# Inverse norms of q and k: clip and power on GpSimd in place of logarithm, exponential and Newton steps

## The chip, the cores and the metric

The kernel runs on the 8 cores of one Trainium2 chip. Each core computes 4 of the 32 sequences and exchanges nothing with the others. The metric is the device time of the slowest core in microseconds. A core has five engines with queues of their own: TensorE (PE), VectorE (DVE), ScalarE (ACT), GpSimd (POOL) and SyncE (SP), which here only issues DMAs. They meet through semaphores.

## The reference, cut to what matters

x has 32 sequences of 256 tokens of 128 features. A first block (layer norm modulated by c, a gated linear recurrence along the tokens, layer norm, residual) is followed by two layers of local attention with 8 heads of 64 and a gated feed-forward part. In a layer, q and k are normalised head by head before the rotation:

```python
def l2norm(t):
    return t / jnp.clip(jnp.linalg.norm(t, axis=-1, keepdims=True), 1e-12)
...
qkv = h @ wqkv
q, k, v = jnp.split(qkv, 3, axis=-1)
q, k, v = (to_heads(q), to_heads(k), to_heads(v))
q = l2norm(q) * qs
k = l2norm(k) * ksc
q, k = rotary_xpos(q, k)
o = local_attention(q, k, v)
x = x + o @ wo
...
h = a * jax.nn.gelu(g, approximate=False)
x = x + h @ w2 + b2
```

A query sees the keys of its own window of 64 tokens and of the one before, at most 64 tokens back.

## The kernel before, in words

Everything is float32 and stays in SBUF from the first load to the last store. A **unit** is one layer of one sequence: units 0 to 3 are layer 1 of sequences 0 to 3, units 4 to 7 are layer 2. A unit's 256 tokens are two tiles of 128 (t = 0, 1). A step is named by what it makes, with its tile and its unit: `qk_ss1.3` is the sum of squares of tile 1 of unit 3.

The order of the work is written out by hand-over: `ORDER` holds, for each of PE, ACT, DVE and POOL, the list of its steps, and each engine issues its list strictly in that order. An entry of PE also names the PSUM bank (`@2`) and how many idle products run ahead of it (`+6`). Every step raises a semaphore of its own name, and a step waits for those that it reads. A step may stand in one engine's list in one unit and in another's in the next; the functions exist on both engines then.

**The opening** (steps b_...) handles the four sequences: row statistics (`b_stats`, `b_aggr`), their logarithm and exponential (`b_ln0`, `b_rstd0`, L605 to L613), normalised rows (`b_xn0`), transposition, modulation (`b_h`), two projections, three tanh steps (`b_tanh`, `b_gate`, and `b_dt` with `b_decay`, L629 to L648), the scan, then two norms along the features: a product with a matrix of 1/128 for the mean and one for the variance (`b_mean1`, `b_var1`, `b_mean2`, `b_var2`, L392 to L404), each with a logarithm and an exponential on ACT (`b_ln1`, `b_rstd1`, L614 to L623). `b_hB` writes a layer's input. ACT has one activation table active at a time; `table_exp` (natural logarithm and exponential) and `table_gelu` (gelu and tanh) load one.

**A unit**: `q_proj` and `v_proj` (L432, L440) project a tile. `qk_sq` on ACT squares q and k (128x1024). `qk_ss` on DVE (L923) sums the squares of each of 16 heads (8 of q, 8 of k), 128x16. Then the inverse norms, the object of the change:
- `qk_clip` (DVE, L929): the sums are held at 1e-24 or above.
- `qk_ln` and `qk_r` (ACT, L682 and L686): rn = exp(-0.5 ln(2^20 ss) + 10 ln 2).
- `qk_na`, `qk_nb`, `qk_nc` (DVE, L933 to L946): one refinement, in three instructions: nwt = ss rn; nwt = -0.5 nwt rn; rn = (nwt + 1.5) rn.
- `qk_n` (DVE, L948) scales q and k out of PSUM by rn, and frees the two banks of `q_proj`.

Then the rotation: `rot_u` by the cosine, `rot_w` by the sine in two halves, `rot` their sum (DVE L988 to L1012 or POOL L1140 to L1164); transposes of q and k and their copies `qT`, `kT`; scores `s_mm`; `s_max`, `s_exp`, `s_rec`, `s_norm` (the softmax, the last on DVE or POOL); transposes `pT_mm` and copies `pT`; `oT_mm`, `oT`, `wo_mm`, the residual `x_attn`; and the feed-forward part c_...: `c_mean`, `c_dev`, `c_sq`, `c_var`, `c_ln`, `c_rstd`, `c_z` (POOL), `c_na`, `c_nb`, `c_xn`, `c_aff`, then three chunks `c_up` (L542, two products each), `c_gelu`, `c_act`, and `c_down` (L554), `x_ffn`, in the last layer `o_comp` and the store.

The tiles `ss` and `rn` have one place per t, so `qk_ss` of the next unit waits for this unit's Newton steps, and `qk_r` for this unit's `qk_n`.

Of the kernel before, what the change touches and what calls it, by code (L numbers as in the profile page):

```python
# [46 lines left out]
LN2 = 0.6931471805599453  # L47
NORM_SHIFT = 20
# [13 lines left out]
        q_proj1.2@6 s_mm0.0@2 s_mm1.0@0 b_mean2.3@4 v_proj1.2@4 q_proj0.2@2 pT_mm01.0@0 qT_mm0.1@1 kT_mm0.1@0
        pT_mm00.0@1 kT_mm1.1@0 oT_mm0.0@1 qT_mm1.1@0 pT_mm10.0@1 pT_mm11.0@0 b_var2.3@5 s_mm1.1@0 oT_mm1.0@2
        s_mm0.1@5 wo_mm.0@2 q_proj1.3@3 c_mean.0@2 v_proj0.3@0 v_proj1.3@1 pT_mm11.1@5 pT_mm10.1@6 c_var.0@2
        qT_mm1.2@5 oT_mm1.1@6 kT_mm1.2@7 pT_mm01.1@2 pT_mm00.1@1 q_proj0.3@6 oT_mm0.1@1 kT_mm0.2@2 qT_mm0.2@5
        c_up2.0@1 c_up0.0@2 c_up1.0@0 s_mm0.2@3 wo_mm.1@5 c_down.0@2 s_mm1.2@0 c_mean.1@5 q_proj1.4@2
        q_proj0.4@4 pT_mm01.2@6 pT_mm00.2@7 v_proj1.4@0 c_var.1@1 v_proj0.4@6 oT_mm0.2@7 qT_mm1.3@7 kT_mm1.3@1
        pT_mm10.2@6 pT_mm11.2@7 qT_mm0.3@1 kT_mm0.3@6 oT_mm1.2@7 c_up1.1@1 c_up0.1@6 s_mm1.3@2 c_up2.1@0
        s_mm0.3@6 c_down.1@0 wo_mm.2@4 kT_mm1.4@0 v_proj1.5@2 c_mean.2@4 v_proj0.5@3 qT_mm1.4@4 q_proj1.5@5
        c_var.2@4 q_proj0.5@0 pT_mm10.3@7 pT_mm01.3@4 pT_mm00.3@7 qT_mm0.4@4 oT_mm0.3@7 c_up0.2@4 kT_mm0.4@7  # L70
        c_up1.2@3 c_up2.2@5 pT_mm11.3@0 s_mm1.4@6 oT_mm1.3@0 s_mm0.4@4 c_down.2@0 wo_mm.3@3 q_proj0.6@1
        kT_mm1.5@0 c_mean.3@4 v_proj1.6@5 pT_mm11.4@0 pT_mm10.4@4 c_var.3@3 q_proj1.6@6 qT_mm0.5@4 oT_mm1.4@3
        pT_mm01.4@0 pT_mm00.4@4 kT_mm0.5@3 v_proj0.6@0 oT_mm0.4@4 qT_mm1.5@5 c_up0.3@3 wo_mm.4@4 c_up1.3@6
        c_mean.4@4 s_mm1.5@2 c_up2.3@4 c_var.4@6 s_mm0.5@0 c_down.3@4 qT_mm0.6@5 kT_mm0.6@7 v_proj0.7@4
        q_proj0.7@2 kT_mm1.6@7 qT_mm1.6@5 q_proj1.7@0 pT_mm11.5@5 pT_mm01.5@7 pT_mm10.5@6 pT_mm00.5@5
        v_proj1.7@7 oT_mm1.5@6 oT_mm0.5@5 c_up1.4@7 c_up2.4@2 c_up0.4@4 s_mm0.6@5 s_mm1.6@3 c_down.4@2 wo_mm.5@7
# [1188 lines left out]
```

## Time and profile before

| | |
|---|---|
| three runs | 252.31, 252.32, 249.47 us; median 252.31 |
| the profiled execution | 251.6 us, span of its slowest core 249.8 us |
| spans of the 8 cores | 244.5 to 249.8 us |
| granted TensorE clock of the cores | 0.952 to 0.993 |
| instructions on that core | 5178; DVE 371, ACT 507, POOL 75 |

The span reaches from the first to the last instruction of a core; the execution's own time is 1.8 us longer. All rows below are of that execution and of core 1, the slowest. A group's row has the source line, engine, operation, output<-input, shapes and count, then busy us, mean ns of one, and the idle time ahead of it with what ended it. Durations of neighbours on one engine can overlap by about 0.1 us.

### The profile page before, as it was taken

To read this page: it belongs to the slowest core of one execution; us is meant where nothing else is said; L and a number is where in the kernel's file an instruction comes from. 1 tells how busy PE (TensorE), PEld (TensorE's weight loads), DVE (VectorE), ACT (ScalarE), POOL (GpSimd) and SP (SyncE) were. 2 spreads that over 40 slices of the span, in tenths; PEclk is the share of its full clock that TensorE was granted. 3 is DMA by queue.
4 is the path that set the end of the run, shared out by engine and by line. 5 is a ranking of instruction groups with operands and counts; after the bars stand their busy time and mean duration, and the time that the engine had idled before them with its cause. 6 is when DMAs were issued, how large, how long until landed. Compare 5 with 4: busy or idle time off the path is not lost.

```text
span 249.8 us, 5178 instructions; the slowest of 8 cores (244.5 to 249.8 us)
## 1 busy us (share of the span) xinstructions
PE 210.4 (84%) x1760; PEld 138.7 (56%) x1760; DVE 194.3 (78%) x371; ACT 178.9 (72%) x507; POOL 104.7 (42%) x75
## 2 busy tenths in 40 slices
...
DMA packets 5275, 8.48 MB, mean 34 GB/s; under 512 B 1025, under 2 KB 2946, under 8 KB 5250
## 3 DMA queue, kind: packets, MB, share of 16 engines
q1 hardware_dynamic: 5106, 7.76, 10.9%
...
q14 instruction: 10, 0.08, 0.1%
HBM read 5.53 MB, written 0.52 MB: 24 GB/s over the span
## 4 chain that ended last, share of the span: by engine, by line
PE 41%; DVE 20%; issue 14%; ACT 14%; POOL 7%; DMA 2%; DVEq 0%; SPq 0%; ACTq 0%; POOLq 0%
PE ps L551 6%; PE ps L436 5%; PE ps L453 4%; DVE qk_w L1005 4%; PE ps L527 4%; PE ps L562 3%; PE ps L492 3%; DVE qk_n L953 3%; ACT L756 3%; PE ps L443 3%; PE ps L483 2%; POOL qk_u L1164 2%; DMA x_row<-in_x 2%; PE ps L508 2%; POOL qk_w L1157 2%
## 5 line engine op out<-in xcount | busy, mean ns | idle before, releaser
L713 ACT ACTIVATE prob<-ps,nmax 128x128 f32<-128x128 f32 x128 | 45.0, 398 | 10.3 <-DVE nmax L968 10.1
L436 PE MATMUL ps<-wq,X 128*128 128x512 f32 x64 | 31.4, 620 | 1.0 <-ACT X L679 0.6
L1157 POOL TENSOR_TENSOR qk_w<-qk_n,rot 128x512 f32<-128x512 f32 x16 | 24.0, 1528 | 18.3 <-DVE qk_n L953 13.1
L1168 POOL TENSOR_TENSOR prob<-prob,lrec 128x1024 f32<-128x1024 f32 x10 | 19.4, 1944 | 28.3 <-DVE lrec L975 28.3
L713 ACT ACTIVATION_READ_ACCUMULATOR prob<-ps,nmax 128x1 f32 x128 | 30.4, 238 | 0.0
L1146 POOL TENSOR_TENSOR qk_u<-qk_n,rot 128x1024 f32<-128x1024 f32 x9 | 22.1, 2460 | 18.1 <-DVE qk_n L953 13.7
L1164 POOL TENSOR_TENSOR qk_u<-qk_u,qk_w 128x1024 f32<-128x1024 f32 x10 | 25.5, 2551 | 7.0 <-DVE qk_w L1005 3.6
L551 PE MATMUL ps<-work,w1s 128*128 128x256 f32 (+1 forms) x96 | 25.1, 408 | 1.8 <-ACT oT_t L727 0.7
L927 DVE TENSOR_REDUCE ss<-qk_sq 128x16 f32<-128x1024 f32 x16 | 19.3, 1210 | 5.0 <-ACT qk_sq L654 4.8
L654 ACT ACTIVATE qk_sq<-ps 128x1024 f32<-128x1024 f32 x16 | 16.6, 1038 | 8.8 <-PE ps L436 8.7
L453 PE MATMUL ps<-idf,qk_u 128*128 128x128 f32 x128 | 19.5, 290 | 2.0 <-ACT oT_t L727 0.7
L551 PEld LDWEIGHTS ps<-work,w1s 128*128 128x128 f32 (+1 forms) x96 | 17.1, 188 | 7.2 <-issue 2.3
L968 DVE TENSOR_REDUCE nmax<-ps 128x8 f32<-128x1024 f32 x16 | 19.3, 1213 | 1.8 <-PE ps L483 1.8
L362 PE MATMUL ps<-avg 128*128 128x128 f32 x50 | 10.8, 376 | 11.2 <-DVE work L851 2.7
L436 PEld LDWEIGHTS ps<-wq,X 128*128 128x128 f32 x64 | 12.0, 198 | 14.4 <-issue 11.9
L453 PEld LDWEIGHTS ps<-idf,qk_u 128*128 128x128 f32 x128 | 15.3, 148 | 8.1 <-issue 4.1
L443 PE MATMUL ps<-wq,X 128*128 128x512 f32 x32 | 16.4, 604 | 3.8 <-DVE work L851 1.4
L492 PE MATMUL ps<-idf,prob 128*128 128x128 f32 x128 | 17.7, 278 | 2.2 <-DVE prob L979 1.4
L953 DVE TENSOR_TENSOR qk_n<-ps,rn 128x1024 f32<-128x1024 f32 x16 | 19.3, 1219 | 0.1
L1005 DVE TENSOR_TENSOR qk_w<-qk_n,rot 128x512 f32<-128x512 f32 x16 | 18.8, 1216 | 0.2
L492 PEld LDWEIGHTS ps<-idf,prob 128*128 128x128 f32 x128 | 14.2, 141 | 7.8 <-ACT prob L713 2.7
...
## 6 DMA issues: line engine op xcount, KB each, us to landing
...
wq<-in_wqkv SPq DMA_DIRECT2D x2, 768.0 KB, 10.0
w1s<-in_w SPq DMA_DIRECT2D x2, 341.0 KB, 10.5
...
```

The costliest lines, as they stand in the source:

```text
L436: last = mm(ps[:, bank_of[f"q_proj{t}", u] + j, :], X[:, u % SEQS, TILE * t:TILE * t + TILE], wq[:, u // SEQS, INNER * j:INNER * j + INNER ...
L443: mm(full(f"v_proj{t}", u), X[:, u % SEQS, TILE * t:TILE * t + TILE], wq[:, u // SEQS, 2 * INNER:3 * INNER], start=True, stop=True).then_i ...
L453: last = nc.tensor.transpose(pairs(name, u)[:, c, :], qk_u[:, t, o:o + 128], idf[:])
L492: last = nc.tensor.transpose(pairs(name, u)[:, j, :], prob[:, t, 4 * r + c, :], idf[:])
L551: last = mm(dst, w1s[:, l, o], crstd[:, b, :], start=True, stop=True)
L713: last = f(prob[:, t, h, :], ps[:, bank_of[f"s_mm{t}", u] + h // 4, o], ACT.Exp, bias=nmax[:, t, h:h + 1], accum_out=lsum[:, t, h:h + 1])
L953: v.tensor_tensor(heads(qk_n[:, t, :], 2 * HEADS), two(f"q_proj{t}", u).rearrange("p b (h d) -> p (b h) d", h=HEADS), rn[:, t, :].unsqueez ...
L1005: last = v.tensor_tensor(both(qk_w[:, t, :])[:, :, :, a], both(qk_n[:, t, :])[:, :, :, b], rot[:, u // SEQS, t, 2:4, a].unsqueeze(2).broad ...
L1146: g.tensor_tensor(both(qk_u[:, t, :]), both(qk_n[:, t, :]), rot[:, u // SEQS, t, 0:2, :].unsqueeze(2).broadcast_to([128, 2, HEADS, DH]), A ...
L1157: last = g.tensor_tensor(both(qk_w[:, t, :])[:, :, :, a], both(qk_n[:, t, :])[:, :, :, b], rot[:, u // SEQS, t, 2:4, a].unsqueeze(2).broad ...
L1164: g.tensor_tensor(qk_u[:, t, :], qk_u[:, t, :], qk_w[:, t, :], ALU.add).then_inc(sig[f"rot{t}"], 1)
L1168: g.tensor_tensor(prob[:, t], prob[:, t], lrec[:, t, :].unsqueeze(2).broadcast_to([128, HEADS, 128]), ALU.mult).then_inc(sig[f"s_norm{t}"], 1)
```

## The change

The clip moves from DVE to POOL. Logarithm, exponential and the three Newton instructions go, and one POOL instruction takes their place, ss to the power of -0.5, with the exponent from a 128x16 tensor that is set once at the start. Semaphores are adapted. All four lists of `ORDER` are new, so that steps stand elsewhere and some change their engine. The number of idle products of PE falls from 25 to 21.

```diff
@@ scalar @@
-            def norm_ln(u, t):
-                act.wait_ge(sig[f"qk_newton{t}"], 4 * u + 1)
-                f(lnss[:, t, :], ss[:, t, :], ACT.Ln, scale=float(2 ** NORM_SHIFT)).then_inc(sig[f"qk_ln{t}"], 1)
-
-            def norm_exp(u, t):
-                act.wait_ge(sig[f"qk_ln{t}"], u + 1)
-                if u >= 1:
-                    act.wait_ge(sig[f"qk_n{t}"], u)
-                f(rn[:, t, :], lnss[:, t, :], ACT.Exp, scale=-0.5, bias=biases[:, 1:2]).then_inc(sig[f"qk_r{t}"], 1)
@@ vector @@
-                v.memset(biases[:, 1:2], NORM_SHIFT / 2 * LN2)
+                v.memset(minus_half[:], -0.5)
...
             def square_sums(u, t):
                 dve.wait_ge(sig[f"qk_sq{t}"], u + 1)
                 if u >= 1:
-                    dve.wait_ge(sig[f"qk_newton{t}"], 4 * u - 2)
+                    dve.wait_ge(sig[f"qk_r{t}"], u)
...
-            def clip(u, t):
...
-            def newton_a(u, t):
...
-            def newton_b(u, t):
...
-            def newton_c(u, t):
...
             def normed(u, t):
-                dve.wait_ge(sig[f"qk_newton{t}"], 4 * u + 4)
+                dve.wait_ge(sig[f"qk_r{t}"], u + 1)
@@ gpsimd @@
+            def clip(u, t):
+                pool.wait_ge(sig[f"qk_ss{t}"], u + 1)
+                g.tensor_scalar(ss[:, t, :], ss[:, t, :], 1e-24, None, ALU.max).then_inc(sig[f"qk_clip{t}"], 1)
+
+            def inverse_root(u, t):
+                pool.wait_ge(sig[f"qk_clip{t}"], u + 1)
+                pool.wait_ge(sig["consts_set"], 1)
+                if u >= 1:
+                    pool.wait_ge(sig[f"qk_n{t}"], u)
+                g.tensor_tensor(rn[:, t, :], ss[:, t, :], minus_half[:], ALU.pow).then_inc(sig[f"qk_r{t}"], 1)
```

The lists, where they differ most. ACT from its start to the first square of q and k:

```diff
-        table_gelu.0 half_tanh.0 table_exp.0 b_ln0.0 b_rstd0.0 b_h.0 table_gelu.0 b_gate.0 b_tanh.0 b_xs.0
-        table_exp.0 b_ln0.1 table_gelu.0 b_dt.0 table_exp.0 b_rstd0.1 b_ln0.2 table_gelu.0 b_decay.0 table_exp.0
-        b_rstd0.2 b_ln0.3 b_rstd0.3 b_xs.1 table_gelu.0 b_tanh.1 b_gate.1 b_xs.2 b_sq1.0 b_tanh.2 b_dt.1
-        b_tanh.3 b_decay.1 table_exp.0 b_ln1.0 b_xs.3 b_rstd1.0 table_gelu.0 b_gate.2 b_sq1.1 b_dt.2 b_gate.3
-        b_dt.3 b_decay.2 b_sq2.0 b_decay.3 table_exp.0 b_ln1.1 b_ln2.0 b_rstd1.1 b_rstd2.0 b_sq2.1 b_sq1.2
+        table_gelu.0 half_tanh.0 table_exp.0 b_ln0.0 b_rstd0.0 b_ln0.1 b_rstd0.1 b_ln0.2 b_rstd0.2 b_ln0.3
+        b_rstd0.3 table_gelu.0 b_gate.0 b_tanh.0 b_xs.0 b_dt.0 b_xs.1 b_tanh.1 b_decay.0 b_gate.1 b_xs.2
+        b_tanh.2 b_xs.3 b_gate.2 b_tanh.3 b_gate.3 b_dt.1 b_decay.1 b_dt.2 b_dt.3 b_decay.2 b_sq1.0 b_decay.3
+        table_exp.0 b_ln1.0 b_rstd1.0 b_sq1.1 b_ln1.1 b_sq2.0 b_rstd1.1 b_ln2.0 b_rstd2.0 b_sq1.2 b_sq1.3
+        b_sq2.1 b_ln1.2 b_rstd1.2 b_ln1.3 b_ln2.1 b_rstd1.3 b_rstd2.1 qk_sq0.0 qk_sq1.0 v_sb0.0 qk_sq1.1
```

DVE after the change, from the first sums of squares through unit 2:

```diff
+        b_xn2.1 b_x1.3 b_hB.1 qk_ss0.0 qk_ss1.0 qk_n0.0 v_sb1.0 qk_n1.0 qk_ss1.1 b_dev2.2 qk_ss0.1 b_dev2.3
+        rot_u1.0 rot1.0 rot_w0.0 qk_n1.1 qk_n0.1 qT1.0 rot_w1.1 s_max1.0 s_max0.0 rot_u0.1 s_rec1.0 rot0.1
+        s_rec0.0 qk_ss0.2 qT0.1 qk_ss1.2 b_xn2.3 kT1.1 pT01.0 qk_n0.2 qk_n1.2 s_max1.1 s_max0.1 x_attn.0
```

POOL, whole, before and after:

```diff
-        b_xh.0 rot_set.0 rot_set.1 b_xh.1 b_xh.2 b_xh.3 b_xn1.0 b_xn1.3 rot1.0 rot_u0.1 rot_w1.1 rot_u1.1 rot1.1
-        s_norm1.0 rot_w1.2 rot_w0.2 rot_u0.2 rot1.2 s_norm0.1 c_z.0 rot0.2 s_norm0.2 rot_u0.3 s_norm1.2 c_z.1
-        rot_w1.4 rot1.4 rot_u0.4 rot_w0.4 s_norm1.3 rot0.4 c_z.2 rot_u1.5 rot_u0.5 rot1.5 s_norm1.4 rot0.5
-        s_norm0.4 c_z.3 rot_w0.6 rot_w1.6 rot0.6 rot_u1.6 s_norm0.5 c_z.4 rot_u0.7 rot0.7 rot_w1.7 s_norm0.6
-        c_z.5 s_norm1.7 c_z.6 c_z.7""",
+        rot_set.0 b_xh.0 rot_set.1 b_xh.1 b_xh.2 b_xh.3 b_xn2.0 b_xn1.3 qk_clip0.0 qk_r0.0 qk_clip1.0 qk_r1.0
+        rot_u0.0 rot_w1.0 qk_clip0.1 qk_clip1.1 qk_r1.1 qk_r0.1 rot0.0 rot_w0.1 rot_u1.1 b_xn2.2 rot1.1
+        s_norm1.0 s_norm0.0 qk_clip0.2 qk_r0.2 qk_clip1.2 qk_r1.2 rot_w0.2 rot_u1.2 rot_u0.2 rot0.2 s_norm0.1
+        rot_w1.2 qk_clip1.3 qk_r1.3 qk_clip0.3 c_z.0 qk_r0.3 rot_w1.3 rot_w0.3 rot_u0.3 c_z.1 s_norm1.2
+        qk_clip0.4 qk_r0.4 qk_clip1.4 qk_r1.4 rot_u0.4 rot_w1.4 rot0.4 rot_u1.4 rot1.4 c_z.2 s_norm1.3 s_norm0.4
+        qk_clip1.5 qk_r1.5 qk_clip0.5 qk_r0.5 rot_u1.5 rot_u0.5 rot_w1.5 s_norm1.4 c_z.3 qk_clip0.6 qk_r0.6
+        qk_clip1.6 qk_r1.6 rot_w0.6 rot_w1.6 rot0.6 rot_u1.6 s_norm1.5 qk_clip0.7 qk_r0.7 qk_clip1.7 qk_r1.7
+        rot_u0.7 c_z.4 s_norm0.6 s_norm1.6 c_z.5 s_norm1.7 c_z.6 c_z.7""",
```

PE's list puts `b_mean1.3`, `b_var2.1`, `b_var1.2` and `b_var1.3` ahead of the first `q_proj`, where they stood behind it. Its ends, from the last `wo_mm` on:

```diff
-        wo_mm.7@4 c_var.6@5 c_mean.7@4 c_var.7@5 c_up1.6@4 c_up0.6@5 c_up2.6@3 c_up1.7@4 c_up0.7@5 c_up2.7@3
-        c_down.6@4 c_down.7@3
+        wo_mm.7@6 c_up1.5@4 c_mean.7@6 c_down.4@0 c_var.7@4 c_up2.6@6 c_up0.6@0 c_up1.6@5 c_down.5@4 c_up0.7@6
+        c_up1.7@4 c_up2.7@5 c_down.6@6 c_down.7@5
```

ACT's list holds 12 table loads ahead of the first `qk_sq` before and 4 after, and 13 and 15 behind it. Steps that change their engine, in counts over the 8 units, before to after: on POOL `rot` 10 to 6, `rot_u` 9 to 11, `rot_w` 8 to 10, `s_norm` 10 to 11 (DVE has the rest of 16 each); from ACT to DVE one `kT`, one `oT`, three `pT`, two `qT` and two `v_sb` copies.

## Rows read from the trace of the kernel before

**Rows 1.** The page's part 1: busy time, share of the span, instructions

```profile
PE 210.4 (84%) x1760; PEld 138.7 (56%) x1760; DVE 194.3 (78%) x371; ACT 178.9 (72%) x507; POOL 104.7 (42%) x75
```

**Rows 2.** Busy times by stretch: us, busy by engine, PE clock, DMA share, GB/s

```profile
0.00:40.00 40.00, 25.96 (x101) 19.25 (x102) 19.81 (x84) 28.90 (x51) 7.81 (x21) 0.98 0.45 139
40.00:90.00 50.00, 39.14 (x268) 22.28 (x271) 40.97 (x69) 30.20 (x85) 17.86 (x11) 0.94 0.05 11
90.00:231.00 141.00, 132.05 (x1332) 88.90 (x1334) 123.04 (x198) 111.26 (x358) 77.58 (x42) 1.00 0.06 14
231.00:250.00 19.00, 13.21 (x68) 8.32 (x64) 10.52 (x23) 8.51 (x15) 1.45 (x2) 0.91 0.06 22
```

**Rows 3.** Timeline of ACT in the opening: start us, us, instruction

```profile
14.82 1.28 ACT L756 ACT_TABLE_LOAD   x1
16.12 0.29 ACT L608 ACTIVATE x_rstd<-x_mv,biases 128x2 f32<-128x2 f32 x1
...
19.51 0.20 ACT L612 ACTIVATE x_rstd<-x_rstd 128x2 f32<-128x2 f32 x1
...
33.22 0.48 ACT L641 ACTIVATE work<-ps,bdt_half 128x256 f32<-128x256 f32 x1
33.57 0.52 ACT L647 ACTIVATE work<-work,biases 128x256 f32<-128x256 f32 x1
...
34.92 1.28 ACT L756 ACT_TABLE_LOAD   x1
```

**Rows 4.** Chain that ended last, in order of time: start us, us, what

```profile
39.94 4.61 PE ps L436 x8
...
134.87 1.89 DVE rn L945
```

**Rows 5.** The same chain from 66 to 100 us: shares by line

```profile
by line: issue 35.4%; POOL qk_u L1164 16.6%; POOL qk_w L1157 14.2%; POOL qk_u L1146 13.6%; DVE qk_w L1005 8.3%; POOL prob L1168 5.6%; DVE qk_n L953 3.6%; PE ps L453 1.8%; PE ps L512 1.1%; PE ps L514 0.3%; DVE rn L945 0.3%; POOLq L1154 0.2%;
```

**Rows 6.** DVE and ACT by line and form: count, busy us, mean ns, idle

```profile
L1005 DVE TENSOR_TENSOR qk_w<-qk_n,rot 128x512 f32<-128x512 f32 x16 | 18.8, 1216 | 0.2
...
L927 DVE TENSOR_REDUCE ss<-qk_sq 128x16 f32<-128x1024 f32 x16 | 19.3, 1210 | 5.0 <-ACT qk_sq L654 4.8
...
L1012 DVE TENSOR_TENSOR qk_u<-qk_u,qk_w 128x1024 f32<-128x1024 f32 x6 | 8.1, 1355 | 0.0
...
L931 DVE TENSOR_SCALAR ss<-ss 128x16 f32<-128x16 f32 x16 | 5.4, 343 | 0.0
...
L690 ACT ACTIVATE rn<-lnss,biases 128x16 f32<-128x16 f32 x16 | 4.8, 307 | 0.3
L945 DVE SCALAR_TENSOR_TENSOR rn<-nwt,rn 128x16 f32<-128x16 f32 x16 | 4.7, 305 | 0.0
...
L940 DVE SCALAR_TENSOR_TENSOR nwt<-nwt,rn 128x16 f32<-128x16 f32 x16 | 3.6, 236 | 0.0
...
L684 ACT ACTIVATE lnss<-ss 128x16 f32<-128x16 f32 x16 | 3.4, 219 | 1.3 <-DVE ss L931 1.2
...
L936 DVE TENSOR_TENSOR nwt<-ss,rn 128x16 f32<-128x16 f32 x16 | 2.6, 170 | 2.8 <-ACT rn L690 2.8
```

**Rows 7.** POOL by line

```profile
L1164 POOL TENSOR_TENSOR qk_u<-qk_u,qk_w 128x1024 f32<-128x1024 f32 x10 | 25.5, 2551 | 7.0 <-DVE qk_w L1005 3.6 <-DVE qk_u L994 3.1 <-POOL qk_w L1157 0.2
L1157 POOL TENSOR_TENSOR qk_w<-qk_n,rot 128x512 f32<-128x512 f32 x16 | 24.0, 1528 | 18.3 <-DVE qk_n L953 13.1 <-issue 5.2
L1146 POOL TENSOR_TENSOR qk_u<-qk_n,rot 128x1024 f32<-128x1024 f32 x9 | 22.1, 2460 | 18.1 <-DVE qk_n L953 13.7 <-issue 4.4
...
L1168 POOL TENSOR_TENSOR prob<-prob,lrec 128x1024 f32<-128x1024 f32 x10 | 19.4, 1944 | 28.3 <-DVE lrec L975 28.3
...
L1135 POOL TENSOR_TENSOR rot<-tab,qks 128x64 f32<-128x64 f32 x8 | 2.4, 318 | 0.0
```

**Rows 8.** Timeline of PE in the tail

```profile
236.07 7.11 PE L551 MATMUL ps<-work,w1s 128*128 128x256 f32 x24 [0.67 <-issue]
```

**Rows 9.** Timeline of POOL beside the long Newton step

```profile
134.39 2.34 POOL L1164 TENSOR_TENSOR qk_u<-qk_u,qk_w 128x1024 f32<-128x1024 f32 x1 [0.17 <-POOL qk_w L1157]
```

More of the change, by code:

```diff
@@ L62 @@
[L62 to L76, printed above, removed]
@@ new lines @@
+        b_z.1@1 b_T0.3@5 b_z.2@2 b_x.2@0 b_z.3@1 b_x.3@3 b_dtmm.1@0 b_dtmm.2@2 b_dtmm.3@1 b_mean1.0@0
+        b_var1.0@0+2 b_mean1.1@0+3 b_mean2.0@1 b_var1.1@0 b_var2.0@0 b_mean1.2@1 b_mean1.3@0 b_mean2.1@2
+        b_var1.2@1 b_var1.3@2 b_var2.1@0 q_proj0.0@3 q_proj1.0@0 v_proj0.0@2 q_proj1.1@5 v_proj1.0@2 b_mean2.2@7
+        q_proj0.1@3 b_mean2.3@0 v_proj1.1@1 v_proj0.1@2 b_var2.2@7 b_var2.3@2 qT_mm1.0@2+3 kT_mm1.0@7
+        qT_mm0.0@2+6 kT_mm0.0@3 s_mm1.0@2 s_mm0.0@4 q_proj0.2@1 q_proj1.2@6 kT_mm0.1@4 qT_mm0.1@5 pT_mm11.0@3
```

137 lines of the change are left out of this document (59 added, 78 removed).

## The prediction

> **What bounds the kernel now.** I read the busy line of the page first, then the busy times by stretch, then the chain that ended last, then single engines. The page's first part names no single culprit: TensorE (PE) is busy for 84% of the span, VectorE (DVE) for 78%, ScalarE (ACT) for 72%, GpSimd (POOL) for 42% [rows 1]. The stretches are clearer [rows 2]. From 0 to 40 us PE has 26 us of work, part of it filler products; from 40 to 90 it is idle for 11 us; from 90 to 231 it is busy 132.1 of 141 us, so only 8.9 us can be won there without taking work from PE; in the last 19 us it is idle for 5.8. DVE beside it has 123.0 of those 141 us. So the middle belongs to PE, closely followed by DVE, and the cheap time lies at the two ends and in the ramp.
>
> The opening is ScalarE's. Between 14.82 and 34.92 us it loads an activation table nine times at 1.28 us each (first and last shown), and the pieces of the chain lie on that engine, one after another [rows 3]. The first projection of the attention layers starts at 39.9 [rows 4].
>
> The ramp is GpSimd's: in 66 to 100 us the chain spends 50% in POOL's rotation and softmax steps (16.6 + 14.2 + 13.6 + 5.6) and 35% in issue [rows 5]. That matters here, since the change gives POOL more to do in exactly that stretch.
>
> **What goes from DVE and ACT.** On DVE, 16 clips and 48 Newton steps go: 5.4 + 2.6 + 3.6 + 4.7 = 16.3 us busy [rows 6]. Their work is 128x16; an unhindered one takes 0.17 us (the mean of the first Newton step), so 64 of them are 10.9 us, and 5.4 us is time in which they stood, in one case for 1.89 us on the chain itself, at 134.87 [rows 4]. On ACT, 16 logarithms and 16 exponentials go, 3.4 + 4.8 = 8.2 us [rows 6]. ACT has 111 of 141 us in the middle [rows 2], so I cost ACT's share at nothing there: PE's work covers it, and without that cover the 8.2 us would be a further gain.
>
> **What comes to POOL.** 16 clips and 16 powers, all 128x16. The trace of before has neither. For the clip the nearest row is a 128x64 product at 0.318 us; from it and the 128x1024 product at 1.94 us [rows 7] the slope is (1.944 - 0.318) / 960 = 1.7 ns an element, which puts 16 elements at 0.24 us; I take 0.2. For the power the low end is the same 0.2 us, if it costs what a product costs. The high end is the longest POOL row, 2.55 us for 64 times the elements [rows 7]: a power made of a logarithm, a product and an exponential in software can cost many times a product. Below nothing is excluded, as two instructions are added and none leaves POOL for them. I take 1.0 us, three times the nearest row in size, and keep 0.2 and 2.55 for the range. That adds 16 x 1.2 = 19 us to POOL.
>
> **What the new order moves.** On POOL four rotation sums go (4 x 2.55 = -10.2), two cosine steps (+4.9), two sine steps of two halves each (4 x 1.53 = +6.1) and one softmax scaling (+1.9) come [rows 7], net +2.7; with the powers POOL goes from 104.7 to about 127 us. On DVE those four sums cost 4 x 1.36 = 5.4 and two sine steps of two halves release 4 x 1.22 = 4.9 [rows 6]; two cosine steps and a scaling leave it, nine PSUM copies come over from ACT, and I count those as cancelling. So DVE is relieved by about 16 us, and nothing I see takes it back. No DMA is moved, and SP's queue waits for the same steps as before; POOL issues none.
>
> **The sum.** (a) Opening. In the new ScalarE order four table loads stand ahead of the first square of q and k, where twelve stood. Of the nine counted above one is left (ahead of the first b_ln1): -8 x 1.28 = -10.2. Against it: the first gate now waits for the logarithm and exponential of three further row blocks, 3 x (0.29 + 0.20) = +1.5; the first b_ln1 waits for the remaining seven tanh-set steps of the other sequences, which start 0.35 us apart (33.22, 33.57), +2.5 [rows 3]; and DVE does about eight short steps of other sequences ahead of the first b_hB, of which I put +1 on the path. Sum -5.2.
> (b) Four more average products of sequences 1 to 3 (b_mean1, b_var1, b_var2) come ahead of the first projection, into PE's idle time. Such a step is one product where a c_up step is two, and six c_up steps take 7.11 us [rows 8], so at most 0.6 us each and 2.4 in all; I take -1.5, since PE's idle time in the opening is broken into pieces.
> (c) Middle. PE's 8.9 us of idle is the most that DVE's relief can give. I take a third, -3; the 1.89 us Newton step on the chain is one such piece.
> (d) Tail. One c_up step (7.11 / 6 = 1.2 [rows 8]) and two c_down, taken at the same 1.2, now stand behind the last wo_mm and one c_var (0.6) ahead of it, so that some 3 us of PE's work leave the saturated stretch for one with 5.8 us idle [rows 2]. But the new order has two more table loads after the opening than before (15 against 13, 1.28 each), one of them between the last layer norms. I count -2.5 + 1.3 = -1.2.
> (e) Ramp. POOL lies on the chain there [rows 5], and four clips and four powers of units 0 and 1 now stand between its steps, 4 x 1.2 = 4.8 us. The new DVE order has 1.2 to 2.6 us of other work between the sums of squares of a tile and its scaling: for tile 0 of unit 0 just the other tile's sum, 1.21 us [rows 6], for the others two such pieces. A clip, a power and two hand-overs are about 1.4 us, so DVE stands little, but POOL's own later steps shift. I take +1 for DVE and POOL together.
> Sum: -5.2 - 1.5 - 3 - 1.2 + 1 = -9.9, on 251.6 us for the profiled execution (span 249.8, 1.8 us around it), 241.7. The median of the runs shown is 252.31, 0.7 above that execution; I forecast **241.5 us**.
>
> **A rule against it.** A Newton step of some 0.17 us took 1.89 us at 134.87 and ended with POOL's rotation sum, which ran from 134.39 to 136.73 [rows 4, 9]. The Trainium skill (SBUF — State Buffer, "SBUF: two separate sides") says that VectorE with two SBUF inputs and GpSimd take one port pair by an exclusive lock, held for a whole instruction. The trace agrees, with those 1.89 us. By that rule each power would be a further hold, and the outcome is the second rival below.
>
> **Rivals.** First, the power is slow. With a power of p, two tiles need 2 x (0.2 + p + 0.2) from the first sum to the second scaling, and the new order covers about twice 1.9 us of it. The 10.9 us of gains without (e) are used up when the uncovered part is 10.9 / 8 = 1.4 us a unit: 2p + 0.8 = 5.2, p = 2.2 us. At p = 4 the excess is 8.8 - 3.8 = 5.0 us a unit, 8 x 5.0 = 40, less 10.9: **281 us**; at 2.55 it is 2.1 x 8 - 10.9 = +6, **258 us**. For it: POOL takes about twice DVE's time for a rotation sum (2.55 against 1.36). Against: nothing but size, 16 elements. Slower by over 2% starts near p = 2.5.
> Second, no gain after the opening: every clip and power holds DVE back. 16 x 1.2 = 19 us of holds stand against 16 us released, so (c) is gone and turned by +3, and POOL's shift (e) is +4 rather than +1, nearly all of those 4.8 us, because the ramp's chain runs through it: 251.6 - 5.2 - 1.5 - 1.2 + 3 + 4 = **250.7 us**, no change. For it: half of the chain in the ramp is POOL's. Against: a hold costs DVE only where it wants the port at that moment, and the long holds of 2.5 us remain the same.
> Third, PE is filled entirely: (c) gives 7 of 8.9, and the ramp's 11 us of idle shrink by 4: **233 us**. Against: the ramp is a chain of dependent steps.
>
> **How the numbers follow.** Forecast 0.58 (its own range 235 to 247), slow power 0.17, no gain 0.17, PE filled 0.08. About 2% is what a measurement of this kernel can tell from no change, 247.3 and 257.4 as bounds. Faster: 0.58 + 0.08 + 0.01 of the second = 0.67. Slower: 0.15 of the first. Same: 0.18. The range reaches down to 232.5 and up to 257, leaving out the powers over 2.5 us and little else.
>
> **What would show it.** Right: four table loads before about 25 us; the first q_proj at 34 to 35 us; a power of 0.5 to 1.6 us; no 128x16 instruction on DVE but the sums; PE idle of 6 us or less between 90 us and the last wo_mm. The forecast is wrong if the power takes over 2.2 us and DVE waits for it ahead of the scaling; if the first projection starts where it did; or if it starts earlier and the chain then stands in POOL's steps until the lead is gone.

## The result, and the profile after

The changed kernel takes 254.94 us (median of 4 runs, 254.73 to 255.65), the kernel before 251.73 (4 runs, 249.47 to 252.32). The ratio is 1.0149, with a 95% interval of 1.008 to 1.0219: **1.5% slower**, clear of no change, though not of 2%, where 241.5 us, 4% faster, had been forecast. In the experiments below the times are medians of all runs, while the ratios leave out runs in which some cores had a lower granted clock; where too few others were left, no ratio is given, and single runs or the spans of the undisturbed cores are compared.

The page's part 1, of the kernel after; it answers to [rows 1]:

```profile
PE 212.9 (84%) x1752; PEld 140.9 (56%) x1752; DVE 182.0 (72%) x314; ACT 161.8 (64%) x458; POOL 164.6 (65%) x111
```

DVE and ACT are relieved, by 12 and 17 us of busy time. POOL got 60 us more, where 22 had been expected. The rows by line of POOL in the kernel after say where most of it comes from:

```profile
L1093 POOL TENSOR_TENSOR rn<-ss,minus_half 128x16 f32<-128x16 f32 x16 | 47.0, 2940 | 1.2
L1086 POOL TENSOR_SCALAR ss<-ss 128x16 f32<-128x16 f32 x16 | 6.1, 386 | 4.1 <-DVE ss L905 4.0
```

DVE's scalings, in the kernel before and in the one after:

```profile
L953 DVE TENSOR_TENSOR qk_n<-ps,rn 128x1024 f32<-128x1024 f32 x16 | 19.3, 1219 | 0.1
L912 DVE TENSOR_TENSOR qk_n<-ps,rn 128x1024 f32<-128x1024 f32 x16 | 19.6, 1224 | 19.9 <-POOL rn L1093 19.9
```

One power takes 2.94 us, longer than the 128x1024 rotation sum beside it in [rows 7] (2.55 us) although it has one 64th of the elements. DVE stood for 19.9 us in front of its scalings, at 15 of the 16, and each time until a power ended. Before, its idle time there was 0.1 us.

The busy times by stretch, of the kernel after, with the columns and stretches of [rows 2] and then the ramp cut in two:

```profile
0.00:40.00 40.00, 32.28 (x103) 22.59 (x104) 25.81 (x94) 23.30 (x53) 9.39 (x22) 0.87 0.48 139
40.00:90.00 50.00, 33.94 (x218) 20.85 (x216) 29.24 (x32) 22.18 (x60) 41.99 (x24) 0.80 0.05 11
90.00:231.00 141.00, 128.68 (x1300) 85.58 (x1298) 112.66 (x159) 104.04 (x327) 111.75 (x64) 1.00 0.05 13
231.00:250.00 19.00, 18.02 (x136) 11.88 (x134) 13.57 (x31) 12.24 (x21) 1.45 (x2) 1.00 0.05 16
...
60.00:90.00 30.00, 22.73 (x180) 15.32 (x180) 15.77 (x18) 14.67 (x47) 23.31 (x14) 0.68 0.01 1
```

The opening improved as meant: the first projection starts earlier (shown further below). PE is busy for 32.3 of 40 us there, but that overstates the gain, as the same products take longer at the lower granted clock, 0.87 against 0.98 (the variance products 0.51 us each against 0.39). The ramp lost: PE has 33.9 us of 50 against 39.1, with fewer products (218 against 268), while POOL is busy for 42.0. There the power sits on the engine that was on the chain already [rows 5]. In the middle PE's busy time fell as well, from 132.1 to 128.7. The mean granted clock from 60 to 90 us fell to 0.68, a mix of the two levels (1.2 and 2.4 GHz), after PE had been idle for nearly 9 of the 20 us before. How much of the ramp's loss is the clock's own was not separated.

A timeline of DVE and POOL at unit 4, of the kernel after (start us, us, instruction, in brackets the idle time before it and what ended it):

```profile
125.05 1.22 DVE L905 TENSOR_REDUCE ss<-qk_sq 128x16 f32<-128x1024 f32 x1 [0.53 <-ACT qk_sq L644]
...
126.76 1.22 DVE L905 TENSOR_REDUCE ss<-qk_sq 128x16 f32<-128x1024 f32 x1 [0.17 <-ACT qk_sq L644]
126.79 2.93 POOL L1093 TENSOR_TENSOR rn<-ss,minus_half 128x16 f32<-128x16 f32 x1
127.90 0.68 DVE L945 COPY pT_t<-ps 128x512 f32<-128x512 f32 x1
129.70 0.25 POOL L1086 TENSOR_SCALAR ss<-ss 128x16 f32<-128x16 f32 x1
129.76 1.23 DVE L912 TENSOR_TENSOR qk_n<-ps,rn 128x1024 f32<-128x1024 f32 x1 [1.18 <-POOL rn L1093]
130.03 2.92 POOL L1093 TENSOR_TENSOR rn<-ss,minus_half 128x16 f32<-128x16 f32 x1
...
132.98 1.22 DVE L912 TENSOR_TENSOR qk_n<-ps,rn 128x1024 f32<-128x1024 f32 x1 [1.68 <-POOL rn L1093]
```

The two powers of a unit run one behind the other on POOL, so the second scaling comes 8 us after the first sum began. Beside the first scaling, DVE has one sum, one copy and two short steps to do meanwhile.

### The profile page after: what moved, and what is told of

It reads as the page before. It is cut to its first block, busy times and chain, and to the rows that moved or that the text cites. A ratio compares the mean times of both kernels' runs of the same rounds, so it can differ in the third digit from the quotient of the medians.

```text
span 252.9 us, 5097 instructions; the slowest of 8 cores (248.4 to 252.9 us)
## 1 busy us (share of the span) xinstructions
PE 212.9 (84%) x1752; PEld 140.9 (56%) x1752; DVE 182.0 (72%) x314; ACT 161.8 (64%) x458; POOL 164.6 (65%) x111
## 4 chain that ended last, share of the span: by engine, by line
PE 31%; POOL 14%; DVE 7%; issue 6%; ACT 3%; DVEq 0%; POOLq 0%
POOL rn L1093 8%; PE ps L541 8%; PE ps L517 4%; PE ps L552 4%; POOL prob L1134 3%; PE ps L482 3%; PE ps L473 3%; DVE qk_n L912 2%; PE ps L443 2%; ACT prob L693 2%; PE ps L456 1%; PE ps L498 1%; PE ps L525 1%; PE ps L530 1%; POOL qk_w L1123 1%
## 5 line engine op out<-in xcount | busy, mean ns | idle before, releaser
L693 ACT ACTIVATE prob<-ps,nmax 128x128 f32<-128x128 f32 x128 | 45.0, 384 | 12.3 <-DVE nmax L927 12.1
L1093 POOL TENSOR_TENSOR rn<-ss,minus_half 128x16 f32<-128x16 f32 x16 | 47.0, 2940 | 1.2
L426 PE MATMUL ps<-wq,X 128*128 128x512 f32 x64 | 32.6, 646 | 5.5 <-ACT X L669 3.5
L912 DVE TENSOR_TENSOR qk_n<-ps,rn 128x1024 f32<-128x1024 f32 x16 | 19.6, 1224 | 19.9 <-POOL rn L1093 19.9
L1123 POOL TENSOR_TENSOR qk_w<-qk_n,rot 128x512 f32<-128x512 f32 x20 | 31.1, 1576 | 2.1 <-DVE qk_u L971 1.9
L1134 POOL TENSOR_TENSOR prob<-prob,lrec 128x1024 f32<-128x1024 f32 x11 | 23.9, 2179 | 12.6 <-DVE lrec L934 12.6
L693 ACT ACTIVATION_READ_ACCUMULATOR prob<-ps,nmax 128x1 f32 x128 | 28.6, 224 | 0.0
L927 DVE TENSOR_REDUCE nmax<-ps 128x8 f32<-128x1024 f32 x16 | 19.5, 1220 | 10.8 <-PE ps L473 10.6
L1112 POOL TENSOR_TENSOR qk_u<-qk_n,rot 128x1024 f32<-128x1024 f32 x11 | 26.8, 2445 | 0.0
L644 ACT ACTIVATE qk_sq<-ps 128x1024 f32<-128x1024 f32 x16 | 16.5, 1043 | 12.1 <-PE ps L426 12.1
L1154 POOL TENSOR_TENSOR work<-work 128x256 f32<-128x256 f32 x8 | 5.8, 728 | 26.8 <-ACT work L722 26.8
L541 PEld LDWEIGHTS ps<-work,w1s 128*128 128x128 f32 (+1 forms) x96 | 15.9, 178 | 7.7 <-DVE qk_n L912 3.5
L473 PEld LDWEIGHTS ps<-kT_t,qT_t 64*64 64x64 f32 x512 | 14.5, 138 | 7.6 <-issue 7.6
L473 PE MATMUL ps<-kT_t,qT_t 64*64 64x128 f32 (+1 forms) x512 | 18.6, 273 | 0.0
## 6 DMA issues: line engine op xcount, KB each, us to landing
w1s<-in_w SPq DMA_DIRECT2D x2, 341.0 KB, 10.9
```

What stands on the lines that cost most here:

```text
L426: last = mm(ps[:, bank_of[f"q_proj{t}", u] + j, :], X[:, u % SEQS, TILE * t:TILE * t + TILE], wq[:, u // SEQS, INNER * j:INNER * j + INNER ...
L473: last = mm(dst, queries, keys, start=False, stop=True, skip_group_check=True)
L541: last = mm(dst, w1s[:, l, o], crstd[:, b, :], start=True, stop=True)
L693: last = f(prob[:, t, h, :], ps[:, bank_of[f"s_mm{t}", u] + h // 4, o], ACT.Exp, bias=nmax[:, t, h:h + 1], accum_out=lsum[:, t, h:h + 1])
L912: v.tensor_tensor(heads(qk_n[:, t, :], 2 * HEADS), two(f"q_proj{t}", u).rearrange("p b (h d) -> p (b h) d", h=HEADS), rn[:, t, :].unsqueez ...
L927: v.tensor_reduce(nmax[:, t, :], two(f"s_mm{t}", u).rearrange("p b (c k) -> p (b c) k", c=4), AX.X, ALU.max, negate=True).then_inc(sig[f"s ...
```

## The experiments

**The power replaced by a product.** Everything else, order and waits, stays; the inverse norms are left out.

```diff
-                v.memset(minus_half[:], -0.5)
+                v.memset(minus_half[:], 0.17)
...
-                g.tensor_tensor(rn[:, t, :], ss[:, t, :], minus_half[:], ALU.pow)
+                g.tensor_tensor(rn[:, t, :], ss[:, t, :], minus_half[:], ALU.mult)
```

> The changed kernel with its order untouched, but POOL's power replaced by a product of the same shape with the constant 0.17 (so the inverse norms are left out: rn = 0.17 ss, of the same size as the true one). Theory A, the power's 2.93 us stand between the sums and the scaling: the instruction falls to about 0.25 us, DVE's 19.9 us of waiting ahead of qk_n goes, and the time falls to 239 to 244 us. Theory B, the new order itself is worse in the ramp (late transposes, PE at the lower clock): the time stays at 249 us or more.

Measured: 236.98 us, ratio 0.9453 (0.9415 to 0.9491), below even theory A's 239 to 244. The same place in its timeline, DVE and POOL:

```profile
114.96 1.22 DVE L905 TENSOR_REDUCE ss<-qk_sq 128x16 f32<-128x1024 f32 x1 [0.47 <-ACT qk_sq L644]
...
116.72 0.22 POOL L1093 TENSOR_TENSOR rn<-ss,minus_half 128x16 f32<-128x16 f32 x1
...
118.41 1.22 DVE L912 TENSOR_TENSOR qk_n<-ps,rn 128x1024 f32<-128x1024 f32 x1
...
119.86 1.22 DVE L912 TENSOR_TENSOR qk_n<-ps,rn 128x1024 f32<-128x1024 f32 x1
```

The second scaling starts 4.9 us after the first sum began instead of 7.9, and no wait stands before either. So the duration of this one instruction is the whole loss and more: 0.0696 of the time of before, 17.5 us, or 1.1 us for each power, of the 2.66 us by which it is longer than the product.

**Half the width.** The power for the eight q heads, a product for the eight k heads (the inverse norms of k are left out).

```diff
-                g.tensor_tensor(rn[:, t, :], ss[:, t, :], minus_half[:], ALU.pow)
+                g.tensor_tensor(rn[:, t, 0:HEADS], ss[:, t, 0:HEADS], minus_half[:, 0:HEADS], ALU.pow)
+                g.tensor_tensor(rn[:, t, HEADS:2 * HEADS], ss[:, t, HEADS:2 * HEADS], minus_half[:, HEADS:2 * HEADS], ALU.mult)
```

> The changed kernel with the power on the 8 heads of q alone and the product with 0.17 on the 8 heads of k (the inverse norms of k are left out). If the power costs by the element: 1.5 us and a product of 0.25, and by theory A about half of what the first kernel gains, 245 to 249 us. If it has a fixed price per instruction: still 2.9 us, and 254 us or more. Theory B: 252 to 255 us either way.

Measured: 241.1 us, ratio 0.9617 (0.9587 to 0.9646), so the price goes by the element, but more than the expected half of the loss is gone. POOL's rows by line in that kernel:

```profile
L1094 POOL TENSOR_TENSOR rn<-ss,minus_half 128x8 f32<-128x8 f32 x16 | 26.9, 1681 | 1.2
L1095 POOL TENSOR_TENSOR rn<-ss,minus_half 128x8 f32<-128x8 f32 x16 | 3.3, 203 | 0.0
```

From 0.28 to 1.88 us an inverse norm costs 0.0164, 4.1 us for the kernel; from 1.88 to 2.94 us it costs 0.0532, 13.4 us. The first 1.6 us are mostly covered by what the order puts between sum and scaling, the last 1.06 us are not: for each us by which the 16 inverse norms get longer, the kernel first loses 2.6 us, then 12.6.

**The power's price by itself.** In the kernel before, some extra instructions at POOL's start.

```diff
+            for k, n in enumerate((16, 4, 8, 32, 16)):
+                g.tensor_tensor(po[:, k, 0:n], pa[:, 0:n], pe_[:, 0:n], ALU.pow)
+            g.tensor_tensor(po[:, 5, 0:16], pa[:, 0:16], ph[:, 0:16], ALU.pow)
+            g.tensor_tensor(po[:, 6, 0:16], pa[:, 0:16], pone[:, 0:16], ALU.pow)
+            g.tensor_tensor(po[:, 7, 0:16], pa[:, 0:16], pe_[:, 0:16], ALU.mult)
```

> The kernel before with eight extra instructions at POOL's start, where it is idle, on tensors of their own: powers of 128x16, 128x4, 128x8, 128x32, 128x16 with exponent -0.5, 128x16 with exponent 2, 128x16 with exponent 1, and a product of 128x16. By the element: about 0.9, 1.6 and 5.6 us for 4, 8 and 32 columns; by the instruction: 2.9 us for all. If the price hangs on the exponent, 2 and 1 are cheaper than -0.5. The product: 0.2 us. The time is not the point: POOL's first step of the opening is late by some 5 us.

POOL's rows by line and form (pe_ is -0.5, ph 2, pone 1; the last row is the product):

```profile
L1209 POOL TENSOR_TENSOR po<-pa,pe_ 128x16 f32<-128x16 f32 x2 | 5.8, 2907 | 0.7 <-DVE pe_ L795 0.7
L1209 POOL TENSOR_TENSOR po<-pa,pe_ 128x32 f32<-128x32 f32 x1 | 5.4, 5427 | 0.0
L1210 POOL TENSOR_TENSOR po<-pa,ph 128x16 f32<-128x16 f32 x1 | 2.9, 2898 | 0.0
L1211 POOL TENSOR_TENSOR po<-pa,pone 128x16 f32<-128x16 f32 x1 | 2.9, 2898 | 0.0
L1209 POOL TENSOR_TENSOR po<-pa,pe_ 128x8 f32<-128x8 f32 x1 | 1.6, 1636 | 0.0
L1209 POOL TENSOR_TENSOR po<-pa,pe_ 128x4 f32<-128x4 f32 x1 | 1.0, 1011 | 0.0
L1212 POOL TENSOR_TENSOR po<-pa,pe_ 128x16 f32<-128x16 f32 x1 | 0.3, 308 | 0.0
```

From 4 to 32 elements a partition the slope is (5427 - 1011) / 28 = 158 ns an element, with 0.38 us beside it. The exponents -0.5, 2 and 1 cost the same. A product of that size is 0.31 us.

**The old chain, or a part of it, in the new order.** In the first of these the clip, logarithm, exponential and three Newton steps return, the clip right behind the sum, the Newton steps right ahead of the scaling; ScalarE's two steps stand where the trace of the run with products had room. In the second the Newton steps are left out (the refinement is missing). In the third, which was run twice, one pair of ScalarE's steps moves ahead.

```diff
 "scalar"
+        ... qk_sq0.0 qk_sq1.0 v_sb0.0 qk_ln0.0 qk_r0.0 qk_ln1.0 qk_sq1.1 qk_r1.0 ...
 "vector"
-        ... qk_ss0.0 qk_ss1.0 qk_n0.0 v_sb1.0 qk_n1.0 ...
+        ... qk_ss0.0 qk_clip0.0 qk_ss1.0 qk_clip1.0 qk_na0.0 qk_nb0.0 qk_nc0.0 qk_n0.0 v_sb1.0 ...
 "gpsimd"
-        ... qk_clip0.0 qk_r0.0 qk_clip1.0 qk_r1.0 rot_u0.0 ...
+        ... rot_u0.0 ...
...
 third: "scalar"
-        ... qk_r1.5 table_gelu.0 c_gelu0.2 c_gelu1.2 pT00.4 c_gelu2.2 oT1.3 table_exp.0 qk_ln0.5 qk_r0.5 ...
+        ... qk_r1.5 qk_ln0.5 qk_r0.5 table_gelu.0 c_gelu0.2 c_gelu1.2 pT00.4 c_gelu2.2 oT1.3 table_exp.0 ...
```

> The changed kernel's order of the four engines, with the norm chain of the kernel before put back into it: clip and three Newton steps on VectorE right after the sum and right before the scaling, logarithm and exponential on ScalarE. If the new order carries the gain and the power alone the loss (theory A): first q_proj near 36 us, time 239 to 243 us, ratio 0.95 to 0.965, that is 2 to 6 us above the run with products and 12 to 16 us below the changed kernel. If the gain of the run with products came from the 16 us that VectorE gave up and not from the order (theory B): 247 to 252 us, ratio 0.98 to 1.0.

> As e4_old_norm without the three Newton steps; the refinement of the inverse norms is left out. Both theories agree that it is not slower than e4_old_norm; the gap between the two is the price of 48 small VectorE instructions (12 to 13 us busy) in the new order. Theory A: 236 to 240 us, a gap of 2 to 4 us. Theory B: 239 to 241 us, a gap of 8 us or more.

> As e5_ln_exp (the new order, logarithm and exponential on ScalarE, no Newton steps; their refinement is left out), with one pair of ScalarE's steps, the logarithm and exponential of unit 5's tile 0, issued ahead of the table load and the three gelus of layer 2 instead of behind them. In e5_ln_exp VectorE's only wait for an inverse norm is this one, 4.2 us, and the fifth unit's second scaling came 6.5 us later than in the run of products against 2.2 us at the unit before. If that one wait is what e5_ln_exp lost (theory A): 239 to 243 us, ratio 0.95 to 0.97, and no wait of VectorE for an inverse norm is left. If small steps on ScalarE cost the new order as such (theory B): 245 to 247 us.

> The kernel of e11_ln_exp_early once more (Newton steps left out). Theory A (one late pair of ScalarE steps was all that e5_ln_exp lost): 238 to 241 us, ratio 0.945 to 0.96. Theory B (small ScalarE steps cost the new order as such): 244 us or more.

Measured: 271.29 us with the whole chain, every core between 262.9 and 268.6 in the profiled execution, against 250.88 for the kernel before: both theories fell. Without the Newton steps 246.18 us, above both theories again. With the one pair moved, 238.42 us in one run and, run again, **241.64 us, ratio 0.9626 (0.9582 to 0.9669)**, faster than both kernels; of that pair's theories A held, within its first range and a little above its second. A part of the reason why the whole chain failed so badly is in its timeline of DVE and POOL, here one of eleven such places:

```profile
133.29 2.45 POOL L1143 TENSOR_TENSOR qk_u<-qk_n,rot 128x1024 f32<-128x1024 f32 x1 [4.37 <-DVE qk_n L950]
133.44 2.33 DVE L933 TENSOR_TENSOR nwt<-ss,rn 128x16 f32<-128x16 f32 x1
135.81 0.17 DVE L937 SCALAR_TENSOR_TENSOR nwt<-nwt,rn 128x16 f32<-128x16 f32 x1
```

The scaling of one tile releases a cosine step on POOL, and the other tile's Newton step, next on DVE, starts just behind it, takes 2.33 us instead of 0.17 and ends with POOL's instruction. Ten of the 48 Newton steps and one clip took 1.18 to 2.33 us, and each ended within 0.05 us of a POOL product; in the kernel before three Newton steps and two clips were held like that, for 0.62 to 2.02 us. This is the rule that the prediction took from the Trainium skill (SBUF — State Buffer, "SBUF: two separate sides"), and these 2.33 us agree with it. The eleven holds add up to 15 us, of the 25 us by which the Newton steps made this order slower (271.29 against 246.18); the other 10 were not separated. So this run measures one bad placement of small steps, and not what the order is worth.

**The power and the product in the old order.** The order of the kernel before, the norm steps of DVE and ACT taken out, clip and power put into POOL's list behind what the trace of before had run by then; then the same with a product (inverse norms left out). Beside them the kernel before without its Newton steps (refinement left out).

```diff
 "gpsimd"
-        b_xh.0 rot_set.0 rot_set.1 b_xh.1 b_xh.2 b_xh.3 b_xn1.0 b_xn1.3 rot1.0 rot_u0.1 ...
+        ... b_xn1.0 qk_clip0.0 qk_r0.0 qk_clip1.0 qk_r1.0 b_xn1.3 rot1.0 qk_clip0.1 qk_r0.1 ...
...
 without the Newton steps: "vector"
-        ... qk_clip1.0 qk_na0.0 b_xn2.1 qk_nb0.0 qk_nc0.0 qk_n0.0 qk_na1.0 rot_u0.0 qk_nb1.0 ...
+        ... qk_clip1.0 b_xn2.1 qk_n0.0 rot_u0.0 ...
```

> The order of the kernel before, with clip and power on POOL in place of logarithm, exponential and Newton steps. If the power's duration is on the path in any order that gives DVE less than 3 us between a sum and its scaling (theory A): slower than the changed kernel, 258 to 268 us, ratio 1.025 to 1.065, with DVE waiting on the power by 20 us or more. If the new order is what makes the power late (theory B: the loss belongs to the order, not to the instruction): 246 to 252 us, ratio 0.98 to 1.0.

> The kernel of e6_old_order_pow once more: old order, clip and power on POOL. If the power costs the old order half of what it costs the new (theory A, by spans of undisturbed dies): 254 to 257 us, ratio 1.01 to 1.025, which is 8 to 10 us above the old order with products. If the price is the same in both orders (theory B): 263 to 266 us, ratio 1.05 or more.

> The order of the kernel before, with clip and a product in the place of the power on POOL; the inverse norms are left out. With e6_old_order_pow it gives the price of the power in the old order, with the run of products in the new order what the order is worth when the norms cost nothing. If the new order is worth its forecast gain by itself (theory A: opening, ramp and tail, 5 to 8 us): 241 to 246 us, ratio 0.96 to 0.98, and the power costs 10 to 15 us in either order. If all of the gain came from taking the norm chain off VectorE and ScalarE (theory B): 236 to 239 us, ratio 0.94 to 0.955. Cores that no slower die disturbs are to be compared, in spans.

> The kernel before without its three Newton steps, order otherwise the same; the refinement of the inverse norms is left out. By the prediction's term for the middle, VectorE's relief is worth about 3 us in the old order: 247 to 250 us, ratio 0.98 to 0.993. If the relief is the larger part of what the run with products gained (theory B): 241 to 245 us, ratio 0.955 to 0.975. If it is covered by TensorE: 251 to 252.5 us.

Measured: with the power, run a second time, 257.75 us, ratio 1.0296 (1.0239 to 1.0354). With the product 246.88 us, ratio 0.9843 (0.9766 to 0.992). Without the Newton steps the slowest of the cores that kept the higher clock has a span of 244.8 us (median of six runs), against 248.9 in the seven runs of the kernel before beside them, -4.1 us. The four corners, as ratios to the kernel before:

| | product, 0.28 us | power, 2.94 us | the power costs |
|---|---|---|---|
| old order | 0.9843 | 1.0296 | 0.0453, 11.4 us |
| new order | 0.9453 | 1.0149 | 0.0696, 17.5 us |
| the new order gives | 0.0390, 9.8 us | 0.0147, 3.7 us | |

So the order and the power are not two separate terms: by this table the power takes 6 us out of what the order could give, give or take 3 by the four intervals. The corner of old order and power is the least certain. Its four runs took 254.28, 257.10, 258.39 and 263.46 us, and the one comparable run of the first time 255.85; the two lowest of the four alone would put it at a ratio of 1.02 and the price there at 9 us rather than 11.4, against 8 to 10 expected. Theory B of that run, the same price in both orders, does not hold either way. The old order with products came out just above theory A's range, and theory B, that all of the gain was the norm chain's, does not hold.

**Where in the kernel the power is paid.** From the starts of DVE's scalings in the traces, the later tile of each unit, in us:

| unit | 0 | 1 | 2 | 3 | 4 | 5 | 6 | 7 |
|---|---|---|---|---|---|---|---|---|
| power (after) | 47.6 | 61.0 | 89.6 | 111.4 | 133.0 | 160.6 | 179.5 | 203.5 |
| product | 44.1 | 53.0 | 79.2 | 100.9 | 119.9 | 145.3 | 161.5 | 184.8 |
| behind | 3.5 | 8.0 | 10.4 | 10.5 | 13.1 | 15.3 | 18.0 | 18.7 |

More than half of the lag is there by unit 2. To test this, the product stands for the power in units 0 to 2 alone (their inverse norms are left out):

```diff
+                other, op = (factor, ALU.mult) if u < 3 else (minus_half, ALU.pow)
-                g.tensor_tensor(rn[:, t, :], ss[:, t, :], minus_half[:], ALU.pow)
+                g.tensor_tensor(rn[:, t, :], ss[:, t, :], other[:], op)
```

> The changed kernel with the product in place of the power in units 0 to 2 only (6 of 16 powers; the inverse norms of these units are left out). Against the run of products the scalings of the changed kernel are late by 10 us at unit 2 and by 18 us at unit 7. If the ramp pays more for a power than the middle does, since there nothing else is ready for TensorE (theory A): about 10 us back, 244 to 247 us. If every power costs the same 1.1 us (theory B): 6.7 us back, 248 to 249.5 us.

> The kernel of e12_product_first3 once more (inverse norms of units 0 to 2 left out). Theory A (the ramp pays more for a power than the middle): 244 to 247 us, ratio 0.97 to 0.985. Theory B (every power costs 1.1 us): 248 to 249.5 us.

Measured, when run a second time (the five runs of the first time, median 259.29 us, could not be compared): 244.12 us, ratio 0.9737 (0.9692 to 0.9782). The six powers of the ramp cost 1.0149 - 0.9737 = 0.0412, 10.4 us, or 1.7 us each; the other ten 0.9737 - 0.9453 = 0.0284, 7.1 us, or 0.7 us each. Theory A.

The traces of the four corners say the same, and where the two orders differ. Medians of the eight cores of one execution each, in us:

| | first projection starts | from there to unit 2's later scaling | from there to the end |
|---|---|---|---|
| kernel before | 39.0 | 46.5 | 161.9 |
| new order, power (after) | 35.6 | 51.7 | 163.4 |
| new order, product | 34.9 | 42.6 | 155.9 |
| new order, product in units 0 to 2 | 34.8 | 41.6 | 163.8 |
| old order, power | 39.2 | 44.2 | 167.8 |
| old order, product | 38.5 | 44.5 | 159.5 |

Behind unit 2 the power costs about the same in both orders, 7.5 us in the new and 8.3 in the old. In the ramp it costs 9.1 us in the new order and nothing in the old, where DVE stood for 2.1 us in front of the first six scalings against 7.9 in the kernel after. So what order and power take from each other lies in the ramp.

**Is it DVE's standing?** 14 of the 16 scalings (the expectation says 13) moved one to three steps later in DVE's list.

```diff
-        ... qk_ss1.4 pT11.2 qk_n0.4 c_aff.1 qk_n1.4 qT1.3 s_max0.3 c_act2.1 rot_w0.4 ...
+        ... qk_ss1.4 pT11.2 c_aff.1 qk_n0.4 qT1.3 s_max0.3 qk_n1.4 c_act2.1 rot_w0.4 ...
```

> The changed kernel with 13 of the 16 scalings moved one to three steps later in VectorE's list, behind steps of other units; all else as it was. If the power's price is VectorE standing at the head of its queue (theory A, about 20 us of waits, 14 of the 16 scalings): VectorE's waits on the power fall below 8 us and the time to 244 to 251 us, ratio 0.97 to 0.995. If the price is the latency from sum to scaling on the way to the scores, whoever waits (theory B): the waits move to other lines and the time stays at 253 to 258 us, ratio 1.005 to 1.025.

Measured: 261.77 us, ratio 1.0414 (1.0332 to 1.0495): slower still. DVE's longest waits in that kernel, by what was waited for (us in total, times, longest):

```profile
DVE nmax L927 <- PE ps L473: 16.4, 9, 7.0
...
DVE qk_n L912 <- POOL rn L1093: 4.7, 5, 2.0
```

The waits on the power did fall, from 19.9 to 4.7 us, and the time rose by 0.0265 of the time of before, 6.7 us. The maxima of the scores now wait 16.4 us for PE, against 10.6 in the kernel after. Theory A had the waits right and the time wrong: taking DVE's standing away did not give its time back, so the 19.9 us are where the loss shows. That fits theory B: the way from sum to scaling to rotation to scores costs, and a scaling put later makes it longer. But the time rose beyond theory B's range as well, which is not explained further, and as the move itself lengthens that way, this run does not show that standing costs nothing.

**The second power of each pair off POOL.** Its tile gets a clip on DVE, logarithm and exponential on ACT (for these eight the refinement is left out).

```diff
 "gpsimd"
-        ... qk_clip0.0 qk_r0.0 qk_clip1.0 qk_r1.0 rot_u0.0 rot_w1.0 qk_clip0.1 qk_clip1.1 qk_r1.1 qk_r0.1 ...
+        ... qk_pclip0.0 qk_r0.0 rot_u0.0 rot_w1.0 qk_pclip1.1 qk_r1.1 ...
 "scalar"
+        ... qk_sq0.0 qk_sq1.0 v_sb0.0 qk_ln1.0 qk_sq1.1 qk_r1.0 qk_sq0.1 ...
```

> The changed kernel with the second power of each pair taken off POOL: that tile's clip is on VectorE and its inverse norms by logarithm and exponential on ScalarE, without Newton steps (their refinement is left out for these eight). POOL keeps eight powers, 23.5 us. If the second power of a pair, which ends 3.2 us after the first, carries about half of the price (theory A): 243 to 248 us, ratio 0.965 to 0.985. If a logarithm and an exponential in ScalarE's queue cost as much as the power they replace (theory B): 250 to 255 us.

Measured: 251.23 us, ratio 1.0006 (0.9962 to 1.0051), in theory B's range. But it holds the late pair of ACT's steps that cost the kernel without Newton steps 4.5 us (246.18 to 241.64), and DVE stands for 4.3 us at that one pair here too, so it does not decide between the two; it was not tried with the pair moved.

## Why the prediction was wrong

**The step that failed** is the cost of the power: "I take 1.0 us, three times the nearest row in size". It measured 2.94 us, beyond even the upper bound of 2.55 us that had been taken from the longest POOL row. At 1.0 us the runs with products and with half the width put the kernel at 0.9453 + 0.0164 x 0.72 / 1.60 = 0.953, 240 us; that step alone turns a correct sign into a wrong one. Neither row that bounded it was of the same kind of instruction: a product says nothing of a power on this engine.

**The ramp (e)** hangs on that step and failed with it: +1 us was put for DVE and POOL together, and the six powers of units 0 to 2 cost 10.4 us. With products that stretch is 3.8 us shorter than before (42.6 against 46.5, and 44.5 in the old order with products), a gain in the ramp that the sum did not count; with the power it is 5.2 us longer. "A clip, a power and two hand-overs are about 1.4 us, so DVE stands little": they are 2.94 + 0.39 and two hand-overs, against a cover of 1.2 to 2.6 us.

**The opening (a)** had its mechanism right, its size a little too large. ACT's timeline in the kernel after shows four table loads before 25 us:

```profile
1.16 1.28 ACT L737 ACT_TABLE_LOAD   x1 [1.16 <-PEq L1228]
...
4.35 1.28 ACT L736 ACT_TABLE_LOAD   x1
...
11.59 1.28 ACT L737 ACT_TABLE_LOAD   x1
...
23.32 1.28 ACT L736 ACT_TABLE_LOAD   x1
```

and PE's timeline has the first projection:

```profile
36.24 2.31 PE L426 MATMUL ps<-wq,X 128*128 128x512 f32 x5
```

Over the eight cores the median start of this step is 39.0 us before and 35.6 after, 3.5 us earlier, and 4.1 us in the run with products, where 5.2 had been counted and 34 to 35 us named. A part of what is missing may lie in the granted clock, which was not tested: from 24 to 33 us it was 0.81 on the two cores of the kernel after that start this step first, at 33.53 and 34.33 us, and 0.50 to 0.66 on the six others, at 34.50 to 37.38.

**The four products (b)** were not tried alone. **DVE's relief (c)** was put at 3 us: the kernel before without Newton steps gained 4.1 us by spans, the old order with products, where clips, logarithms and exponentials have gone from DVE and ACT as well, 4.0 (0.0157). In the old order the term was about right. In the new order with products all that follows unit 2's later scaling, the tail included, takes 6.0 us less than before (155.9 against 161.9), where (c) and (d) together had been put at 4.2. **The tail (d)** was put at -1.2: from the start of the last output projection to the end of the span it takes 249.8 - 230.4 = 19.4 us before and 252.9 - 233.9 = 19.0 after, -0.4. Together, the change with nothing paid for the power was forecast at -10.9 and measured at -13.8 (products in place of powers); the new order carries 9.8 us of that. By the eight cores' medians these gains are 4.1 us in the opening, 3.8 in the ramp and 6.0 behind it.

**The first rival** named the mechanism that decided, at a chance of 0.17, with a break-even of p = 2.2 us. Between half width and full width the kernel before is met at 1.88 + (1.0 - 0.9617) / 0.0532 x 1.06 = 2.64 us, by linear interpolation. At 2.94 us its formula gives 8 x (2 x 2.94 + 0.8 - 3.8) - 10.9 = +12.1, 264 us; 255 was measured. It had 10.9 us to lose where there were 13.8, and took the excess of every unit as lost, where the ten powers behind the ramp cost only 0.7 us each.

**The second rival**, that each power holds DVE back, is refuted by DVE and POOL's timeline in the kernel after:

```profile
108.40 2.92 POOL L1093 TENSOR_TENSOR rn<-ss,minus_half 128x16 f32<-128x16 f32 x1
109.30 0.42 DVE L1019 SCALAR_TENSOR_TENSOR work<-work 128x256 f32<-128x256 f32 x1
109.63 1.22 DVE L971 TENSOR_TENSOR qk_u<-qk_u,qk_w 128x1024 f32<-128x1024 f32 x1
```

A rotation sum with two inputs in SBUF runs wholly inside a power and takes 1.22 us, less than the mean of such sums in that kernel (1.33 us); in all, 27 us of DVE's work ran beside powers, and no step of DVE ended with one. By the Trainium skill's rule (SBUF — State Buffer, "SBUF: two separate sides") a GpSimd instruction that reads SBUF keeps a VectorE instruction with two SBUF inputs waiting to its end; the Newton steps beside POOL's products agree, this sum beside a power does not. The measurement decides: this power did not hold DVE.

**The third rival**, PE filled entirely, did not come about: PE's busy time in the middle fell to 128.7 us, where the run with products has 136.2 of the 141.
